# 32 instead of 12 unread matmuls behind the first scores of each small-head attention round

## The chip, the cores and the metric

The kernel runs on one core of one Trainium2 chip. The metric is the device time of one execution in microseconds. Before the change it is 7292.51 us, the median of 3 runs (7268.03 to 7298.66).

## The reference

The kernel computes a chain of eight blocks on `x` of shape 32 x 128 x 128 (32 samples, 128 tokens, 128 channels), with a context of 32 x 77 x 128 and a condition of 32 x 128. The blocks are slot attention, product keys, a transformer block, attention with experts, a recurrent decoder with attention, a mixture of experts, a stack of six transformer layers, and a ternary feed-forward. Two of them hold attention with 16 heads of 8 channels, which is what the changed function computes:

```python
# attention beside the experts, once
attn = jnp.einsum('bqhd,bkhd->bhqk', q, k) / jnp.sqrt(jnp.asarray(hd, x.dtype))
attn = jax.nn.softmax(attn, axis=-1)
attn_out = jnp.einsum('bhqk,bkhd->bqhd', attn, v).reshape(B, S, D)

# six layers: self attention over 128 tokens, cross attention over 77, feed-forward
def _attn(q, k, v, mask):
    scores = jnp.einsum('bqhd,bkhd->bhqk', q, k) / np.float32(np.sqrt(HD))
    scores = jnp.where(mask[:, None, None, :], jnp.float32(-jnp.inf), scores)
    w = jax.nn.softmax(scores, axis=-1)
    return jnp.einsum('bhqk,bkhd->bqhd', w, v)
for i in range(NL):
    ...
    x = x + _attn(q, k, v, src_mask).reshape(B, L, D) @ so_w[i].T      # self
    ...
    x = x + _attn(q, k, v, ctx_mask).reshape(B, L, D) @ co_w[i].T      # cross
    x = x + (jax.nn.gelu(xn @ f1_w[i].T + f1_b[i], approximate=False) @ f2_w[i].T + f2_b[i])
```

## The kernel before, in words

The stages run one after another, with a barrier between them. In each stage every engine has its own program, written out by hand, and the engines meet on semaphores. No planner orders anything: the order of the source is the order of each queue.

Small-head attention is shared by the expert stage and the six layers. It is one pipeline in three parts: `small_tensor` (TensorE), `small_vector` (VectorE) and `small_scalar` (ScalarE). One call of each handles one round, that is all 32 samples. There are 13 rounds: one in the expert stage, and in each of the six layers one of self attention (keys 128) and one of cross attention (keys 77).

For sample u a round goes like this. TensorE writes the scores of all heads (line 190, in layers ahead of it the mask rows of line 174) into four PSUM banks. VectorE takes the maximum over the keys in two halves (line 268) and splits it in two bf16 parts (lines 275 and 276). TensorE turns these peaks by a matmul with the identity (line 198, `turn_peaks`), VectorE spreads them (line 281), and TensorE computes the scores again, now transposed and on top of the spread shift (lines 210 and 214, `again`). ScalarE takes the exponential in two halves (line 310). TensorE multiplies by the values (line 228, `values`), ScalarE copies the result out (line 318), TensorE turns it back (line 236, `flip`), and VectorE divides by the denominators (lines 287 and 288).

TensorE's order in the loop for sample u is: turn the peaks of u, scores of u + 1, values of u - 1, in layers a part of the output projection (`meanwhile`), scores again of u, flip of u - 1. So when a round begins, nothing but `scores(0)` is there to do until VectorE has the peaks of sample 0, and the first value matmuls come only behind the scores of sample 2.

Between `scores(0)` and the loop stands `keep_clock(n, FLAT)` (lines 160 to 164). It issues n matmuls of a 128 x 128 matrix of bf16 ones with 256 moving columns of ones, into the bank `FLAT`, whose first halves are overwritten later by `values`. Nothing reads them, nothing waits for them, and they wait for nothing. They stand in TensorE's queue ahead of `turn_peaks(0)`.

Ahead of a cross round VectorE has a small job that ahead of a self round it has not: `bias_rows(step, f2b[:], f2b_raw[:])` (lines 333 to 342), six small steps that prepare the feed-forward's bias, just before `small_vector`.

Of the kernel before, what the change touches and what calls it, by code (L numbers as in the profile page):

```python
# [67 lines left out]
def build(nc, dram, out):  # L68
    with ExitStack() as ctx:
# [87 lines left out]
        AGAIN, SPARE, FLAT, PEAKS = (0, 4), 2, 6, 7  # L157
        AREA = slice(256, 512)

        def keep_clock(n, bank):  # L160

            for _ in range(n):
                nc.tensor.matmul(ps[:, bank, 0:2 * S].rearrange("p (s k) -> p s k", s=2), ones_b[:],
                                 ones_b[:].unsqueeze(1).broadcast_to([128, 2, S]), start=True, stop=True, skip_group_check=True)

        def small_tensor(pe, first, units, keys, q_of, km_of, vt_of, low_of, ready, ready_values, meanwhile=None, area_free=None):
# [11 lines left out]
            def scores(u):  # L178
                N = first + u
                ready(u)  # L180
                if N >= 1:
                    pe.wait_ge(sem["peaks_ready"], N)
                if low_of:
                    lay_low(u, (2, 3))
                if N >= 2:
                    pe.wait_ge(sem["exp_done"], 2 * N - 3)
                if low_of:
                    lay_low(u, (0, 1))
                for r in range(QUAD):
                    last = nc.tensor.matmul(view(r), q_of(u)[rows(r), :], km_of(u)[rows(r), :, :],  # L190
                                            start=(low_of is None), stop=True, skip_group_check=True)
                last.then_inc(sem["scores_done"], 1)
# [44 lines left out]
                last.then_inc(sem["o_flipped"], 1)  # L237

            scores(0)
            keep_clock(12, FLAT)  # L240
            for u in range(units):
                turn_peaks(u)
                if u + 1 < units:
# [1276 lines left out]
        def stage_attn_experts():  # L1520
            with ExitStack() as st:
# [61 lines left out]
                with nc.Block() as block:  # L1583
# [7 lines left out]
                    def _(pe):  # L1591
# [74 lines left out]
                        def ready_values(u):  # L1666
                            if u % U == 0:
                                pe.wait_ge(sem["spread"], u // U + 1)

                        small_tensor(pe, 0, B, S, lambda u: qr[:, u * S:(u + 1) * S],  # L1670
                                     lambda u: km[:, (u // U) % 2, :, (u % U) * S:(u % U + 1) * S],
                                     lambda u: vt[:, (u // U) % 2, u % U], None, ready, ready_values)
# [741 lines left out]
        def stage_layers():  # L2414
            with ExitStack() as st:
# [130 lines left out]
                with nc.Block() as block:  # L2546
# [43 lines left out]
                    def _(pe):  # L2590
# [67 lines left out]
                        def attend(r, keys, low, m):  # L2658
                            a = attention(r)

                            def ready(u):
                                g = u // U
                                if u % U == 0:
                                    pe.wait_ge(sem["masked_v"], 2 * (a + 1))
                                    pe.wait_ge(sem["masked_a"], (QUAD * NG - 2) * a + QUAD * g + 2)
                                    pe.wait_ge(sem["table_ready"], job(r, g, 0) + 1)
                                if u == 0:
                                    pe.wait_ge(sem["rope_done"], 2 * NG * (a + 1))
                                    pe.wait_ge(sem["xnT_ready"], NG * (r + 1))
                                    pe.wait_ge(sem["v_read"], NG * (a + 1))  # L2670

                            def ready_values(u):
                                if u % U == 0:
                                    pe.wait_ge(sem["spread"], NG * a + u // U + 1)

                            small_tensor(pe, B * a, B, keys, lambda u: qr[:, u * S:(u + 1) * S],
                                         lambda u: km[:, (u // U) % 2, :, (u % U) * keys:(u % U + 1) * keys],
                                         lambda u: vt[:, (u // U) % 2, u % U], lambda u: low[:, u * keys:(u + 1) * keys],
                                         ready, ready_values, during(r, m), area_free(r))
# [562 lines left out]
```

## Time and profile before

| what | value |
|---|---|
| median of 3 runs (lowest, highest) | 7292.51 us (7268.03, 7298.66) |
| profiled execution, its own time | 7288.66 us |
| its span, first to last instruction | 7286.9 us |
| mean granted clock of TensorE | 0.845 |
| TensorE matmuls busy | 6043.0 us, 83% |
| VectorE busy | 4754.2 us, 65% |
| ScalarE busy | 2860.9 us, 39% |
| GpSimd busy | 1028.0 us, 14% |

The profile is of one execution. A share of busy time is a mean over stages with different limits. The granted clock of TensorE has two levels here, 0.5 (1.2 GHz) and 1.0 (2.4 GHz), and a number between is a mean over a stretch. In a timeline, "idle before" is the time in which the engine had nothing running ahead of that instruction, with the instruction that ended the wait.

### The profile page before, as it was taken

The numbers are of one execution on the slowest core, as the hardware profiler recorded it, in microseconds if no ns is written. First come the engines' busy times: TensorE is split into PE (matmuls) and PEld (weight loads), VectorE is DVE, ScalarE is ACT, GpSimd is POOL, SyncE is SP. The second block draws the span as 40 slices with busy tenths as digits, with TensorE's granted clock in tenths as the row PEclk, the third lists the DMA queues.
The fourth block names the chain that finished last, engine by engine and source line by source line (L and its number), as shares of the span: only waits on it lengthen the run. The fifth ranks groups of instructions, "written<-read, shape, count | busy, mean of one in ns | idle before, by whom it ended". The sixth has DMA issues, their size and how long they took to land. (4 is left out here: it accounts for less than half of the span.)

```text
span 7286.9 us, 188420 instructions
## 1 busy us (share of the span) xinstructions
PE 6043.0 (83%) x79720; PEld 4386.4 (60%) x79720; DVE 4754.2 (65%) x16855; ACT 2860.9 (39%) x4942; POOL 1028.0 (14%) x922
## 2 busy tenths in 40 slices
PE   4454568888889788888799798989989989999897
PEld 3343446566667477777677566656666666666565
DVE  6777964555548766666544676676765865765765
ACT  2221124444433411111112255556555554654563
POOL 1113522122110200000000210110111111011101
PEclk7666778999989855555699899999989989999998
DMA  1000000000000000000100000000000000000000
GB/s 35 1 0 3 1 30 1 1 1 1 1 5 2 5 3 3 3 3 3 26 1 1 20 2 2 11 2 2 11 2 7 6 2 11 2 2 7 2 2 15
DMA packets 59222, 43.52 MB, mean 6 GB/s; under 512 B 21577, under 2 KB 54157, under 8 KB 58259
## 3 DMA queue, kind: packets, MB, share of 16 engines
q1 hardware_dynamic: 49849, 26.26, 1.3%
q8 instruction: 628, 10.29, 0.6%
q10 hardware_dynamic: 8538, 5.27, 0.2%
q14 instruction: 207, 1.70, 0.1%
HBM read 29.42 MB, written 2.10 MB: 4 GB/s over the span
## 5 line engine op out<-in xcount | busy, mean ns | idle before, releaser
L268 DVE TENSOR_REDUCE peak<-ps 128x8 f32<-128x1024 f32 (+1 forms) x832 | 817.0, 1024 | 230.9 <-PE ps L190 230.2
L310 ACT ACTIVATE e<-ps,H_lowT_c 77x1024 f32<-77x1024 f32 x384 | 405.1, 1104 | 256.3 <-PE ps L214 256.3
L310 ACT ACTIVATE e<-ps,H_lowT_s 128x1024 f32<-128x1024 f32 x384 | 406.7, 1110 | 238.0 <-PE ps L214 238.0
L228 PEld LDWEIGHTS ps<-e,H_vt 128*32 128x32 f32 (+1 forms) x12288 | 322.8, 113 | 258.5 <-ACT e L310 146.8
L228 PE MATMUL ps<-e,H_vt 128*32 128x128 f32 (+1 forms) x12288 | 437.1, 283 | 23.8 <-DVE xs L288 17.7
L2475 POOL TENSOR_TENSOR H_rstd<-H_veps,neghalf 128x4 f32<-128x4 f32 (+1 forms) x148 | 162.4, 1097 | 2007.6 <-DVE H_veps L2471 2007.6
L214 PE MATMUL ps<-H_qr,H_km 32*128 32x128 f32 (+1 forms) x12288 | 436.7, 279 | 0.0
L214 PEld LDWEIGHTS ps<-H_qr,H_km 32*128 32x128 f32 (+1 forms) x12288 | 412.8, 171 | 15.5 <-issue 3.2
L190 PE MATMUL ps<-H_km,H_qr 32*128 32x512 f32 (+1 forms) x3072 | 403.6, 547 | 0.0
L2166 ACT ACTIVATE F_rz<-F_gsum 128x32 f32<-128x32 f32 x256 | 58.6, 229 | 822.9 <-DVE F_gsum L2111 822.9
L318 ACT ACTIVATE oT<-ps 128x512 f32<-128x512 f32 x416 | 248.4, 597 | 323.3 <-PE ps L228 318.1
L287 DVE RECIPROCAL den<-ps 128x16 f32<-128x16 f32 x416 | 107.2, 258 | 309.5 <-PE ps L236 306.6
L281 DVE TENSOR_TENSOR shift<-ps,own_row 128x512 bf16<-128x512 f32 x416 | 283.4, 681 | 14.6 <-PE ps L198 14.6
L236 PE MATMUL ps<-ident,oT 128*128 128x128 f32 x1664 | 281.6, 293 | 4.9 <-ACT oT L318 4.9
L2021 PE MATMUL ps<-F_hp,F_encW 128*128 128x2 f16 x8192 | 253.9, 165 | 2.2 <-PEq L81 2.2
L2047 PE MATMUL ps<-F_eT,F_ctxp 77*128 77x2 f16 x8192 | 254.0, 166 | 0.0
L2293 PEld LDWEIGHTS ps<-G_w,G_hid 128*128 128x128 f32 x2048 | 238.8, 192 | 20.2 <-issue 18.6
L2047 PEld LDWEIGHTS ps<-F_eT,F_ctxp 77*128 77x128 f16 x8192 | 241.3, 104 | 0.0
L2021 PEld LDWEIGHTS ps<-F_hp,F_encW 128*128 128x128 f16 x8192 | 238.2, 104 | 3.0 <-issue 3.0
L2293 PE MATMUL ps<-G_w,G_hid 128*128 128x128 f32 x2048 | 239.0, 275 | 0.0
L2266 PE MATMUL ps<-G_nT,G_w 128*128 128x512 f32 x512 | 233.3, 600 | 0.0
L1233 PE MATMUL ps<-pT,D_vv 77*64 77x128 f32 (+1 forms) x2048 | 162.4, 308 | 82.9 <-ACT pT L1342 57.0
(633 smaller groups left out, 13932.1 us busy)
## 6 DMA issues: line engine op xcount, KB each, us to landing
H_f<-in_L_xcond_f_w SPq DMA_DIRECT2D x12, 256.0 KB
H_nw<-in_L_xcond_n_w SPq DMA_DIRECT2D x18, 128.0 KB, 2.2
A_cond<-in_cond ACTq DMA_DIRECT2D x1, 2048.0 KB, 11.6
G_w<-in_L_ffn_w SPq DMA_DIRECT2D x8, 256.0 KB
G_w<-in_L_ffn_w ACTq DMA_DIRECT2D x8, 256.0 KB, 7.9
out_x<-x_all SPq DMA_DIRECT2D x1, 2048.0 KB, 8.7
ctx_rows<-in_ctx SPq DMA_DIRECT2D x1, 1232.0 KB
D_wq<-in_L_xcond_attn_wq SPq DMA_DIRECT2D x2, 512.0 KB
```

Of the source, the lines that this page charges most:

```text
L190: last = nc.tensor.matmul(view(r), q_of(u)[rows(r), :], km_of(u)[rows(r), :, :], start=(low_of is None), stop=True, skip_group_check=True)
L214: last = nc.tensor.matmul(ps[0:keys, bank(r), s * S:(s + 1) * S], km_of(u)[rows(r), s, :], q_of(u)[rows(r), :], start=False, stop=True, sk ...
L228: last = nc.tensor.matmul(ps[PAD_COLS * s:PAD_COLS * (s + 1), FLAT, r * S:(r + 1) * S], vt_of(u)[0:keys, QUAD * r + s, :], e[0:keys, half, ...
L236: last = nc.tensor.transpose(ps[:, FLAT, r * S:(r + 1) * S], oT[:, r * S:(r + 1) * S], ident[:, :])
L268: last = nc.vector.tensor_reduce(peak[:, HL * half:HL * (half + 1)], view, AX.X, ALU.max, negate=True)
L281: nc.vector.tensor_tensor(shift[:], ps[:, PEAKS, 0:S].unsqueeze(1).broadcast_to([128, QUAD, S]), own_row[:].unsqueeze(2).broadcast_to([128 ...
L310: nc.scalar.activation(e[0:keys, half, :], ps[0:keys, AGAIN[half]:AGAIN[half] + 2, :].rearrange("p b t -> p (b t)"), ACT.Exp, bias=low(u) ...
L318: nc.scalar.activation(oT[:], ps[:, FLAT, :], ACT.Copy).then_inc(sem["o_read"], 1)
L2021: last = nc.tensor.matmul(scored(k)[:, 2 * j:2 * j + 2], encW[:, i, b, :], hp[:, b, :], start=(i == 1 and j == 0), stop=(i == 0), skip_gro ...
L2047: last = nc.tensor.matmul(attended_bank(k)[:, 2 * j:2 * j + 2], ctxp[:, i, CB * c + j, :], eT[:, c, j, :], start=(i == 1 and j == 0), stop ...
L2266: nc.tensor.matmul(ps[:, bank, :], w1[:, x, c * D:(c + 1) * D], nT[:, g % 2, :], start=True, stop=True).then_inc(sem["proj_done"], 1)
L2293: last = nc.tensor.matmul(per(OUT + m % 2)[:, u, :], hid[:, m % 2, c, u * S:(u + 1) * S], w2[:, x, c, :], start=False, stop=(c == 3), skip ...
```

## The change

The count of unread matmuls ahead of the loop goes from 12 to 32, in all 13 rounds.

```diff
@@ -237,7 +237,7 @@
                 last.then_inc(sem["o_flipped"], 1)
 
             scores(0)
-            keep_clock(12, FLAT)
+            keep_clock(32, FLAT)
             for u in range(units):
                 turn_peaks(u)
                 if u + 1 < units:
```

## Rows read from the trace of the kernel before

**Rows 1.** The page: its head, busy time by engine, TensorE's clock in 40 slices.

```profile
span 7286.9 us, 188420 instructions
...
PE 6043.0 (83%) x79720; PEld 4386.4 (60%) x79720; DVE 4754.2 (65%) x16855; ACT 2860.9 (39%) x4942; POOL 1028.0 (14%) x922
...
PEclk7666778999989855555699899999989989999998
```

**Rows 2.** One line's instructions, line 163: duration in ns, least, median and most.

```profile
L163 PE MATMUL ps<-ones_b x156: 272/273/422, 2286.7 to 6916.5; 128*128 128x256 bf16 x156
```

**Rows 3.** Timelines, heads of cross rounds: start us, duration us, engine, line, operation.

```profile
4881.70 1.31 DVE L338 CAST bias_part<-H_f2b_raw 3x128 bf16<-3x128 f32 x1
...
4882.82 1.49 PE L163 MATMUL ps<-ones_b 128*128 128x256 bf16 x12
...
4884.53 1.51 DVE L268 TENSOR_REDUCE peak<-ps 128x8 f32<-128x616 f32 x2
...
4886.51 0.23 PE L198 MATMUL ps<-ident_b,peak_parts 128*128 128x128 bf16 x1 [2.20 <-DVE peak_parts L276]
...
4893.71 1.94 PE L228 MATMUL ps<-e,H_vt 77*32 77x128 f32 x32
...
5394.82 0.23 PE L198 MATMUL ps<-ident_b,peak_parts 128*128 128x128 bf16 x1 [2.02 <-DVE peak_parts L276]
```

**Rows 4.** Timeline, head of a self round.

```profile
5170.40 1.48 PE L163 MATMUL ps<-ones_b 128*128 128x256 bf16 x12
...
5170.55 2.35 DVE L268 TENSOR_REDUCE peak<-ps 128x8 f32<-128x1024 f32 x2 [1.90 <-PE ps L190]
...
5173.38 0.23 PE L198 MATMUL ps<-ident_b,peak_parts 128*128 128x128 bf16 x1 [1.50 <-DVE peak_parts L276]
...
5179.87 1.08 PE L228 MATMUL ps<-e,H_vt 128*32 128x128 f32 x32
```

**Rows 5.** Timeline, head of the round in the expert stage.

```profile
2286.69 2.74 PE L163 MATMUL ps<-ones_b 128*128 128x256 bf16 x12
...
2289.71 0.23 PE L198 MATMUL ps<-ident_b,peak_parts 128*128 128x128 bf16 x1 [0.28 <-DVE peak_parts L276]
```

**Rows 6.** Windows, whole rounds: from:to, length, busy (count) by engine, clock, DMA.

```profile
2286.69:2452.05 165.36, 142.66 (x2600) 91.59 (x2596) 127.14 (x229) 98.15 (x124) 3.68 (x6) 0.99 0.01 2
4162.79:4338.67 175.88, 162.42 (x2812) 107.09 (x2809) 137.20 (x299) 108.07 (x139) 10.83 (x14) 0.98 0.02 6
4385.81:4547.99 162.18, 146.19 (x2812) 101.19 (x2809) 112.03 (x304) 103.10 (x139) 11.12 (x15) 0.97 0.01 2
4661.89:4835.33 173.44, 159.74 (x2812) 105.49 (x2809) 137.20 (x299) 108.06 (x139) 10.72 (x14) 1.00 0.02 6
4882.82:5053.70 170.88, 156.03 (x2812) 107.91 (x2809) 112.02 (x304) 103.19 (x139) 11.13 (x15) 0.90 0.01 2
5391.31:5562.00 170.69, 156.22 (x2812) 107.91 (x2809) 111.82 (x304) 103.19 (x139) 10.96 (x14) 0.90 0.01 2
5899.59:6072.93 173.34, 159.16 (x2812) 110.26 (x2809) 111.96 (x304) 103.19 (x139) 10.96 (x14) 0.88 0.01 2
```

**Rows 7.** Windows, short stretches at the heads of rounds, same columns.

```profile
4880.00:4887.10 7.10, 3.98 (x46) 2.72 (x44) 6.20 (x13) 0.59 (x1) 2.18 (x3) 1.00 0.00 0
4887.20:4921.10 33.90, 32.75 (x395) 22.06 (x391) 14.50 (x34) 14.82 (x19) 0.61 (x1) 0.50 0.01 2
4170.40:4177.00 6.60, 6.38 (x76) 3.84 (x78) 3.38 (x5) 3.46 (x5) 0.00 (x0) 0.50 0.01 2
2286.30:2289.50 3.20, 3.13 (x16) 1.64 (x12) 2.56 (x4) 0.00 (x0) 0.00 (x0) 0.50 0.00 0
2289.70:2300.00 10.30, 7.52 (x131) 4.64 (x132) 7.48 (x13) 5.01 (x7) 0.00 (x0) 1.00 0.01 2
4392.30:4402.30 10.00, 9.35 (x112) 5.94 (x107) 3.87 (x9) 5.84 (x8) 0.00 (x0) 0.50 0.01 2
```

## The prediction

> **What bounds the kernel now.** I read the page first. TensorE is the busiest engine, 83% of the span, and the clock row shows where it ran at its lower level of 1.2 GHz (0.5) and at 2.4 GHz (1.0) [rows 1]. The changed line runs once at the head of each small-head attention round. The view of that line counts 156 matmuls, 12 in each of 13 rounds, of 273 ns at the median and 422 ns at most [rows 2]. So the change touches 13 places and nothing between them: one round in the attention-with-experts stage (I call it the first round), then self and cross alternating in six layers.
>
> Then the order of work at such a place, by the timeline. In a cross round TensorE writes the scores of sample 0, runs the 12 unread matmuls from 4882.82 and stands idle 2.20 us until VectorE has the peaks. It starts the peak transpose of line 198 at 4886.51, 3.69 us after the first unread matmul. VectorE is late because it still prepares a bias (line 338 and what follows) and begins its peaks only at 4884.53 [rows 3]. In a self round VectorE is free, its two reductions take 2.35 us against 1.51, and the transpose starts at 5173.38, 2.98 us after the first unread matmul, with 1.50 us idle [rows 4]. In the first round the same 12 take 2.74 us, and the transpose comes 3.02 us after their start with only 0.28 us idle [rows 5].
>
> Last, the windows. The nine stretches of [rows 6] are whole rounds, from the first unread matmul to the last output transpose. Self rounds take 173.44 us at clock 1.00, one of six 175.88 at 0.98. (Four more self rounds repeat the row of 173.44.) Cross rounds take 162.18 at 0.97 (the last cross round repeats this row), 170.88 at 0.90 (the fifth of them repeats this row), 170.69 and 173.34 at 0.88. No cross round is without a fall of the clock. The short windows show where: full clock to 4887.10, 0.6 us after the peak transpose, then 0.50 for 33.90 us; in the first cross round 0.50 for 10.00 us from 4392.30, 2.8 us after the transpose [rows 7]. So the attention rounds are bound by TensorE's own time, and six of them lose time at their head to its lower clock.
>
> **What the falls cost.** Two cross rounds differ only in how long the clock was low: (170.88 - 162.18) / (33.9 - 10.0) = 0.364 us lost per us at the lower clock [rows 6, 7]. The third point agrees: clock 0.88 of 173.34 is 41.6 us low, and 158.5 + 0.364 x 41.6 = 173.6. A cross round without a fall would take 162.18 - 3.64 = 158.54 us. The six took 162.18 + 170.88 + 170.69 + 173.34 + 170.88 + 162.18 = 1010.15, against 6 x 158.54 = 951.24: 58.9 us are lost. The one self round with a fall loses 175.88 - 173.44 = 2.4. Together 61.3 us, 0.84% of the kernel.
>
> **The change part by part.** It adds 20 matmuls and 20 weight loads of the same form at each of 13 places: 260 of each. It removes nothing, adds no wait and no DMA. Between the first starts and the last end, 12 of them take 1.49 us at full clock, so one follows the other after (1.49 - 0.27) / 11 = 0.111 us; at the lower clock (2.74 - 0.42) / 11 = 0.211 us [rows 2 to 5]. What is queued behind them on TensorE is the peak transpose; VectorE's spreading of the peaks and all later work of the round wait for it.
>
> - Cross, six places: 32 x 0.111 = 3.55 us from the first start. The transpose starts 3.69 us after it in the round of [rows 3], and 5394.82 - 5391.31 = 3.51 in the third one [rows 3, 6]. VectorE hides all 20. I take 0 (at most 0.04 each). If the clock were low at that time, they would end at 6.75 us and cost 3.1 us each; no cross round shows that.
> - Self, six places: 3.55 against 2.98: 0.57 us each, 3.4 us together.
> - First round: the clock is at 0.50 to 2289.50 and 1.00 from 2289.70 [rows 7]. From 2286.69 to 2289.6, 2.91 / 0.211 = 13.8 matmuls go through, the other 18.2 take 2.0 us, so the transpose starts near 2291.6 instead of 2289.71: 1.9 us.
>
> The added work costs 5.3 us. Bounds: 0 if the peaks came late everywhere, 13 x 20 x 0.211 = 55 us if all of it ran low and nothing hid it.
>
> **What it gives back.** The stretch after the scores in which TensorE does little now ends only with the first value matmuls of line 228. It runs from 4884.31 to 4893.71 in cross (9.4 us, 2.2 of them without any matmul) and from 5171.88 to 5179.87 in self (8.0 us) [rows 3, 4]. The change fills its first part up to the transpose. What stays is 6.5 us in self (5173.38 to 5179.87) and, in cross, about 6.5 - 0.84 = 5.7 us at full clock, as the reductions are 0.84 us shorter. There TensorE still waits for peaks, shifts and the exponential, so falls stay possible. How many? The delay from gap to fall is not fixed (0.6 us and 2.8 us after the transpose, above), so I treat it as chance. For cross I take 1.5 of 6 rounds instead of 6, each at the mean price 58.9 / 6 = 9.8: 14.7 us stay, with ends of 0 and 58.9. For self, the five rounds without a fall are one draw rather than five: they start at equal distances (4661.89, then 5170.40, 508.5 us later [rows 4, 6]), and the one at another distance did fall. Saving some us in each layer breaks that spacing. I take 3 of 6 at 2.4 us: 7.3 us, with ends of 0 and 14.6.
>
> Sum: 61.3 - 14.7 - 7.3 - 5.3 = 34.0 us saved. The profiled execution took 7288.66 us (span 7286.9), 3.85 below the median of the runs shown (7292.51), which is within their spread (7268.03 to 7298.66). 7288.66 - 34.0 = 7254.7.
>
> The Trainium skill bears on whether the gap is the cause. The row shows 2.20 us without a matmul before the fall in cross, and 1.50 us in self rounds that mostly keep their clock [rows 3, 4]. The skill's page "TensorE: Matmul & The Clock Gate", section "Why this matters for your kernels", asks only for the absence of idle gaps longer than any seen here, so by that rule this gap alone would take no clock, and filling it would give none back. By this rule the sum would be rival A's; by the rows of the rounds, which all fall right behind the gap, it is mine. The trace speaks against the rule, since the clock did fall here.
>
> **Rivals.**
>
> A. The clock falls anyway, from the thin work behind the transpose. For: the self round of 175.88 fell although its gap was like its neighbours', and TensorE's part of the 5.7 us is thin in cross. Against: the fall at 4887.10 comes 0.6 us behind the transpose, too early for what follows it to have caused it, and three more cross rounds show a like clock, 0.88 to 0.90 [rows 6, 7]. Then all 58.9 us stay, and only the cost counts, perhaps with a few self falls: 7288.66 + 5.3 = 7294, up to 7306 with five more self falls. About 7296.
>
> B. All falls go. For: the gap is gone, and most self rounds keep the clock with a larger hole than any left in cross. Against: a hole of 6.5 us in self stays. 7288.66 - 61.3 + 5.3 = 7232.7.
>
> C. Slower: the unread matmuls themselves run at the lower clock and hold the transpose. Place: the queue ahead of line 198. Price: 32 x 0.211 = 6.75 us, minus 2.98 (self) or 3.69 (cross): 6 x 3.8 + 6 x 3.1 + 1.9 = 43 us, 7332 if no fall is saved. It decides from the point where the clock is low at the rounds' start. For: so it was in the first round. Against: all twelve others had full clock there.
>
> **How the numbers follow.** My forecast, some falls left, 0.55; A 0.23; B 0.17; C 0.05. The time is that of the forecast, 7254.7. Its own range, with 0 to 3 cross falls and 0 to 6 self falls, is 7233 to 7277. The range for 8 in 10 takes in B and most of A, and 8 us below B, as executions of one kernel lie up to 30 us apart (7268.03 to 7298.66): 7225 to 7296. 0.5% is 36 us, about what a measurement of this kernel can tell from no change; the line is 7256, close to my time. Faster by more than that: B whole, and a good half of the forecast (0.31): 0.48. Slower: C and nothing of A: 0.05. Same: 0.47.
>
> **What would show it.** Right: 416 unread matmuls; the cross transposes still 3.5 to 3.7 us behind the first unread one with under 0.2 us idle; the self ones at about 3.55; cross rounds of about 158.5 us at clock 1.00, with one or two longer. A step is wrong if cross rounds still read 0.90 to 0.97 (the gap was not the cause), if the cross transpose comes later than 3.8 us (VectorE does not hide it), or if self rounds lose far more than 2.4 us each. The forecast as a whole is wrong if the time is above 7280 or below 7225.

## The result, and the profile after

The changed kernel takes 7233.23 us at the median of 4 runs (7224.48 to 7241.79). The kernel before takes 7288.57 us (7268.03 to 7298.66, 4 runs). The ratio is 0.9928, with a 95% interval of 0.9902 to 0.9954: 0.7% faster. The forecast was 7254.7 with a range of 7225 to 7296. The direction was right and the gain was undersized: 34.0 us were forecast, and 55.3 came by the medians. By the two profiled executions it is 7288.66 - 7238.2 = 50.5 us.

The heads of the rounds first, by the timelines of the changed kernel: start, duration, engine, line, operation. They are a cross round, a self round and the first round, and answer to [rows 3], [rows 4] and [rows 5].

```profile
4887.42 3.67 PE L163 MATMUL ps<-ones_b 128*128 128x256 bf16 x32
...
4889.12 1.51 DVE L268 TENSOR_REDUCE peak<-ps 128x8 f32<-128x616 f32 x2
...
4891.10 0.23 PE L198 MATMUL ps<-ident_b,peak_parts 128*128 128x128 bf16 x1
...
5160.85 3.67 PE L163 MATMUL ps<-ones_b 128*128 128x256 bf16 x32
5164.35 0.22 PE L198 MATMUL ps<-ident_b,peak_parts 128*128 128x128 bf16 x1
...
2287.11 5.21 PE L163 MATMUL ps<-ones_b 128*128 128x256 bf16 x32
2292.16 0.22 PE L198 MATMUL ps<-ident_b,peak_parts 128*128 128x128 bf16 x1
```

None of the three transposes on line 198 has idle time ahead of it any more. In cross the transpose starts 3.68 us behind the first unread matmul (3.69 before), so the 20 more are free there. In self it is 3.50 instead of 2.98, in the first round 5.05 instead of 3.02.

The windows over whole rounds, from the first unread matmul to the last output transpose, answer to [rows 6]: length, busy time by engine, clock, DMA.

```profile
2287.11:2455.62 168.51, 146.06 (x2620) 94.33 (x2616) 127.12 (x229) 98.15 (x124) 3.68 (x6) 0.98 0.01 2
4166.97:4340.93 173.96, 161.73 (x2832) 107.36 (x2829) 137.19 (x299) 108.06 (x139) 10.80 (x14) 1.00 0.02 6
4388.09:4549.29 161.20, 147.18 (x2832) 102.57 (x2829) 111.98 (x304) 103.10 (x139) 11.12 (x15) 0.98 0.01 3
4887.42:5046.08 158.66, 144.29 (x2832) 100.59 (x2829) 112.04 (x304) 103.10 (x139) 11.13 (x15) 1.00 0.01 3
5382.50:5540.99 158.49, 144.12 (x2832) 100.58 (x2829) 111.86 (x304) 103.10 (x139) 10.95 (x14) 1.00 0.01 2
6865.76:7026.96 161.20, 147.19 (x2832) 102.59 (x2829) 111.97 (x304) 103.10 (x139) 11.12 (x15) 0.98 0.01 3
```

Four of the six cross rounds now have clock 1.00 and 158.5 to 158.7 us (two rows of them are left out). The other two have 0.98 and 161.20 us. All six self rounds read 173.96 at clock 1.00. The short windows at the heads of two rounds, as in [rows 7]:

```profile
4396.40:4403.10 6.70, 6.70 (x87) 4.57 (x89) 2.05 (x5) 3.46 (x6) 0.00 (x0) 0.50 0.01 2
...
4884.00:4902.00 18.00, 15.32 (x241) 10.39 (x244) 13.37 (x28) 7.39 (x11) 2.65 (x3) 1.00 0.01 2
```

The second stretch is the head of the round in which the kernel before went down for 34 us ([rows 7]); now its clock is 1.00 throughout. The fall in the first cross round comes 4.6 us behind the transpose (4396.4 against 4391.77) and lasts under 7 us.

The balance between the two profiled executions, round by round:

| | before | after | difference |
|---|---|---|---|
| six cross rounds | 1010.1 | 956.9 | -53.2 |
| six self rounds | 1043.1 | 1043.8 | +0.7 |
| first round | 165.4 | 168.5 | +3.1 |
| all else in the span | | | -1.2 |
| span | 7286.9 | 7236.3 | -50.6 |

### The profile page after: what moved, and what is told of

The parts are those of the page before. It is cut to its first block and busy times, and to the rows that moved or that the text cites. A ratio compares the mean times of both kernels' runs of the same rounds, so it can differ in the third digit from the quotient of the medians.

```text
span 7236.3 us, 188940 instructions
## 1 busy us (share of the span) xinstructions
PE 6006.6 (83%) x79980; PEld 4371.1 (60%) x79980; DVE 4753.3 (66%) x16855; ACT 2860.0 (40%) x4942; POOL 1027.8 (14%) x922
## 5 line engine op out<-in xcount | busy, mean ns | idle before, releaser
L228 PE MATMUL ps<-e,H_vt 128*32 128x128 f32 (+1 forms) x12288 | 421.8, 277 | 23.8 <-DVE xs L288 17.8
L214 PE MATMUL ps<-H_qr,H_km 32*128 32x128 f32 (+1 forms) x12288 | 416.0, 270 | 0.0
L214 PEld LDWEIGHTS ps<-H_qr,H_km 32*128 32x128 f32 (+1 forms) x12288 | 393.7, 165 | 13.5 <-issue 0.3
## 6 DMA issues: line engine op xcount, KB each, us to landing
A_cond<-in_cond ACTq DMA_DIRECT2D x1, 2048.0 KB, 13.6
```

The lines of the kernel that those rows point to most:

```text
L214: last = nc.tensor.matmul(ps[0:keys, bank(r), s * S:(s + 1) * S], km_of(u)[rows(r), s, :], q_of(u)[rows(r), :], start=False, stop=True, sk ...
L228: last = nc.tensor.matmul(ps[PAD_COLS * s:PAD_COLS * (s + 1), FLAT, r * S:(r + 1) * S], vt_of(u)[0:keys, QUAD * r + s, :], e[0:keys, half, ...
```

## The experiments

The theory: TensorE does so little between the scores of sample 0 and the peak transpose that its clock falls in every cross round, and the added matmuls there keep it. The rivals: the gain came from the other rounds; it came from where the rounds happen to lie in time; or what counts is idle time, not work.

Falls are counted in the first 50 us of each of the twelve layer rounds, in the one profiled execution of each kernel. "Long" is a stretch of 34 us or more at the lower clock, "short" one of 14 us or less. Nothing lies between in any of them. "Wide" matmuls are the unread ones of 256 columns. The code cuts show the kernel before against the experiment's, that of experiment 6 what it adds to experiment 5.

**1. The additions in the cross rounds alone.**

```diff
-            keep_clock(12, FLAT)
+            keep_clock(32 if keys == CL else 12, FLAT)
```

> 32 unread matmuls in the six cross rounds, 12 in the self rounds and the first round. Theory (the gain is the clock that the cross rounds keep, the additions in the other rounds only cost): the cross rounds read as in the changed kernel, about 158.6 us with at most two at 161.2, the self rounds go back from 173.97 to 173.44 and the first from 168.5 to about 165.4, so 7288.6 - 55 - 6 = about 7228, a little faster than the changed kernel. Rival (self rounds need the filled gap too, now that the rounds start at other distances): some self rounds fall and read 175.9, up to 6 x 2.4 = 15 us back, about 7240. Rival (the gain came from the other rounds): about 7289.

Measured: 7232.13 us (7230.04 to 7245.0, 4 runs), ratio 0.9920 (0.9904 to 0.9937). The time is that of the changed kernel. Cross: none long, five short, one without. Self: none of six fell, with only 12 unread matmuls. The whole gain lies in the cross rounds. I had expected about 7228 us and at most two cross rounds at 161.2; five came, and the profiled execution is longer than the changed kernel's for it (span 7243.2). A cross round with a short fall, the one without, and a self round (from 0.63 us behind its first scores matmul, from where a self round without a fall takes 173.8 us; the windows of self rounds in experiments 3 and 6 start there too):

```profile
4883.07:5044.30 161.23, 147.21 (x2832) 102.57 (x2829) 111.90 (x304) 103.16 (x139) 11.15 (x15) 0.98 0.01 3
6875.28:7033.96 158.68, 144.29 (x2832) 100.59 (x2829) 111.89 (x304) 103.17 (x139) 11.15 (x15) 1.00 0.01 3
4662.06:4835.86 173.80, 160.01 (x2812) 105.40 (x2809) 137.09 (x299) 108.31 (x140) 11.09 (x15) 1.00 0.02 6
```

**2. The additions everywhere but in the cross rounds.**

```diff
-            keep_clock(12, FLAT)
+            keep_clock(12 if keys == CL else 32, FLAT)
```

> 12 unread matmuls in the six cross rounds, 32 in the self rounds and the first round. Theory: the cross rounds keep their falls (162 to 173 us each), the self rounds cost 0.54 more each and the first 3.1, so 7288.6 + 3.2 + 3.1 - 2.4 = about 7292, within 12 us either way as the length of the cross falls varies. Rival (the cross rounds lost their falls because the rounds came to lie at other times, not because their gap was filled): some cross rounds read 158.5, total 7240 to 7270.

Measured: 7269.43 us (7259.9 to 7275.54, 8 runs) against 7288.26 (17 runs), ratio 0.9975 (0.9965 to 0.9986). This misses the 7292 that I expected of my theory, and the time lies in the rival's range, 7240 to 7270; its sign, cross rounds of 158.5 us, did not come. The cross rounds are coded as before and all six still fall, but five of the falls are short. The six take 989.1 us together, 21 less than before. Two of them in the windows of this kernel, each whole round followed by its low stretch:

```profile
4379.59:4542.87 163.28, 147.27 (x2812) 102.00 (x2809) 111.97 (x304) 103.16 (x139) 11.15 (x15) 0.96 0.01 3
5883.76:6057.29 173.53, 159.15 (x2812) 110.16 (x2809) 112.03 (x304) 103.27 (x139) 11.14 (x15) 0.88 0.01 2
...
4383.50:4396.90 13.40, 12.22 (x143) 8.08 (x146) 5.76 (x13) 5.29 (x7) 0.00 (x0) 0.50 0.01 2
5888.70:5929.50 40.80, 39.83 (x476) 27.33 (x478) 17.58 (x42) 18.12 (x24) 0.61 (x1) 0.50 0.01 1
```

In both rounds the same instructions run. The first fell 0.1 us behind its transpose and came back after 13.6 us, the second fell 1.2 us behind it and took 41 us. So the length of a low stretch depends on where in the round it begins, and a change that leaves the cross rounds as they are and only moves them in time can win 19 us.

**3. No unread matmuls.**

```diff
-            keep_clock(12, FLAT)
```

> No unread matmuls in any round. Theory (what TensorE does between the scores and the peak transpose decides): the idle time ahead of the transpose grows to 3.6 us in cross and 2.9 in self, all six cross rounds still fall and most self rounds fall too (175.9 instead of 173.4): 7288.6 + 5 x 2.4 = about 7300, up to 7320 if the low stretches get longer. Rival (12 do nothing at all): 7289, with the self rounds still at 173.4.

Measured: 7287.01 us (7276.04 to 7305.35, 10 runs), ratio 0.9999 (0.9989 to 1.0009). All twelve layer rounds fell, the self rounds too. One of them in the windows, where a round without a fall takes 173.8 us:

```profile
5169.72:5346.63 176.91, 162.18 (x2800) 106.10 (x2797) 137.12 (x299) 108.24 (x140) 11.07 (x15) 0.97 0.02 6
```

The sum is the same nevertheless, since four of the six cross falls were short here: in the profiled executions the self rounds take 16 us more than before and the cross rounds 15 us less. The 12 of the kernel before kept the clock in most self rounds and won nothing in total in this comparison. My 7300 did not come; the rival's time came out, but not its mechanism.

**4. The gap shortened from its other end.** The bias steps of VectorE move from ahead of the cross round into its sample 2; 12 unread matmuls as before.

```diff
                             def pieces(u):
+                                if u == 2 and kind(r) == CROSS:
+                                    bias_rows(step, f2b[:], f2b_raw[:])
                                 if u == B:
...
-                            bias_rows(step, f2b[:], f2b_raw[:])
                             small_vector(dve, step, B * attention(r), B, CL, lambda u: o8[:, u % U, :], during(r))
```

> 12 unread matmuls as before, but VectorE's six bias steps stand no longer ahead of the cross round's first peaks: they run in sample 2 of it. Theory (the wait of TensorE in cross is VectorE's bias work, and the long gap behind the 12 is what takes the clock): the cross transpose starts about 2.1 instead of 3.5 to 3.7 us after the first unread matmul, idle 0.7 instead of 2.2; that alone saves 6 x 1.5 = 9 us less about 1 us per round in sample 2, and the clock is kept in most cross rounds: 7289 - 4 - 45 = about 7240. Rival (only a gap with matmuls in it keeps the clock; a shorter gap is not enough): all six cross rounds still fall, 7280 to 7285.

Measured: 7230.05 us (7221.51 to 7236.53, 4 runs), ratio 0.9914 (0.9898 to 0.9931). The transpose comes 1.55 us earlier in cross, 2.13 us behind the first unread matmul. No fall is long, five are short, one round has none. The head of a cross round, its low stretch, and two whole rounds:

```profile
4877.84 1.48 PE L163 MATMUL ps<-ones_b 128*128 128x256 bf16 x12
4879.97 0.23 PE L198 MATMUL ps<-ident_b,peak_parts 128*128 128x128 bf16 x1 [0.65 <-DVE peak_parts L276]
...
4882.70:4892.70 10.00, 9.35 (x116) 6.06 (x108) 5.20 (x16) 5.70 (x8) 0.00 (x0) 0.50 0.01 2
...
4877.83:5038.48 160.65, 146.19 (x2812) 101.18 (x2809) 111.84 (x305) 103.10 (x139) 11.14 (x15) 0.97 0.01 3
5375.96:5533.37 157.41, 142.37 (x2812) 98.82 (x2809) 111.72 (x305) 103.10 (x139) 11.13 (x15) 1.00 0.01 2
```

Not one matmul was added, and the gain is the same; 6 x 1.55 = 9 us of it are the earlier transposes, less 0.3 us per round in sample 2, and the rest is the clock. I had expected the clock to be kept in most cross rounds, and it fell in five of six; what went is the long falls. So it is the length of the gap that brings them, and VectorE's bias work makes it as long as it is in cross.

**5. Counts fitted to each wait.** The bias moved as in 4, and 19 unread matmuls in cross, 26 in self, 12 in the first round.

```diff
-            keep_clock(12, FLAT)
+            keep_clock(19 if keys == CL else 26 if low_of else 12, FLAT)
```

> The bias steps moved into sample 2 as before, and the unread matmuls fitted to the wait of each kind of round: 19 in cross, 26 in self, 12 in the first round. Theory: the peak transpose is held nowhere (cross 2.77 us after the first scores, self 3.96), cross rounds read 158.0 from their first scores matmul to their end without a fall and 160.4 with a short one, self 174.4, so with no fall 7234.6 - 17.7 = about 7217 and with some falls up to 7228. Rival (the moved bias alone gives all, the count adds nothing): 7230 with four or more cross falls left, as in the kernel with 12.

Measured: 7223.69 us (7213.22 to 7231.47, 4 runs), ratio 0.9903 (0.9882 to 0.9925). Four cross rounds without a fall, two short ones of 3.4 and 6.8 us; no self round fell, and the self transposes are held no longer. It is the lowest time but one, and above the 7217 that I had for no fall at all. Its interval overlaps that of the changed kernel (0.9902 to 0.9954), so that it beats it is likely and not shown.

**6. The thin work behind the transpose filled too.** As 5, with unread matmuls at two more places of each round.

```diff
                 if low_of:
                     lay_low(u, (2, 3))
+                if u == 2:
+                    keep_clock(6, FLAT)
...
                 for r in (2, 3, 0, 1):
+                    if r == 0 and u == 0:
+                        keep_clock(4 if keys == CL else 10, FLAT)
```

> As the fitted kernel, and in each round 4 (cross) or 10 (self and first) unread matmuls between the two pairs of shift rows of sample 0, and 6 more ahead of the wait for the exponential in the scores of sample 2, where TensorE waits anyway. Theory (the falls that are left come from the thin work between the peak transpose and the first values): none of the 12 layer rounds falls, nothing is held by more than 0.1 us, about 7217. Rival (they are not from there): the same one to five short falls as in the fitted kernel, 7220 to 7228.

Measured: 7222.81 us (7216.24 to 7225.49, 4 runs), ratio 0.9902 (0.9882 to 0.9921). None of the twelve layer rounds falls at its head:

```profile
4879.55:5036.97 157.42, 144.26 (x2829) 100.31 (x2826) 111.74 (x305) 103.17 (x139) 11.14 (x15) 1.00 0.01 3
5152.93:5326.98 174.05, 163.40 (x2842) 108.21 (x2839) 137.13 (x299) 108.30 (x140) 11.09 (x15) 1.00 0.02 6
```

That fits falls that come from the thin work, but two of six rounds against none, in one execution each, does not show it. It gives no time over experiment 5: two short falls less save some 3 us, the self rounds pay 0.26 us each, more than the 0.1 I had expected, for six matmuls that hold the scores of sample 2, and the last cross round takes 159.3 us, with a low stretch at its end.

**7. The layers as before, moved in time.**

```diff
-            keep_clock(12, FLAT)
+            keep_clock(12 if low_of else 32, FLAT)
```

> 32 unread matmuls in the first round alone, 12 in all twelve layer rounds: the layers' code is that of the kernel before, only everything from the first round on comes some us later. Theory (the gap makes the clock fall, and where the fall lies in the round decides whether the low stretch is 10 to 14 us or 34 us): all six cross rounds still fall; the number of long ones may change, so anything from 7262 (none long) to 7296 is possible, and the cross rounds read either 162 to 164 or 171 to 174. Rival (the falls hang on the code alone, not on where the rounds lie): four long falls again, 7289 + 3 = 7292.

Measured: 7292.11 us (7275.03 to 7307.23, 10 runs), ratio 0.9998 (0.9981 to 1.0015). All six cross rounds fell, five of them for 34 to 41 us. The time is the one that the rival gave; my theory allowed 7262 to 7296 and so could hardly miss. One move did not turn long falls into short ones, another (experiment 2) did. What they share is the link between place and length. Low stretches of a long and a short fall of this kernel:

```profile
4391.70:4425.60 33.90, 32.95 (x395) 22.04 (x391) 14.54 (x33) 15.33 (x20) 0.61 (x1) 0.50 0.01 1
...
6934.60:6944.60 10.00, 9.35 (x116) 6.34 (x112) 3.70 (x10) 5.43 (x7) 0.00 (x0) 0.50 0.01 2
```

The long one begins 0.8 us behind its transpose, the short one 2.5 us behind it.

**8. Half of the gap filled: 22 in cross, 12 elsewhere.**

```diff
-            keep_clock(12, FLAT)
+            keep_clock(22 if keys == CL else 12, FLAT)
```

> 22 unread matmuls in the six cross rounds, 12 elsewhere: about 1.1 us of the gap stay in cross. Theory (the gain grows as the gap shrinks): no long falls, three to six short ones at 2.5 to 3.7 us each, about 7230 to 7240. Rival (only a gap filled up to the transpose helps): long falls are left, 7255 to 7288.

Measured: 7240.4 us (7239.19 to 7242.15, 4 runs), ratio 0.9927 (0.9909 to 0.9946). TensorE is idle 1.02 to 1.11 us ahead of the cross transposes. All six cross rounds fall, and all are short, four of 6.8 us and two of 10.2. Ten more matmuls bring nearly all that 20 bring. The head of one cross round and its low stretch:

```profile
4880.44 2.58 PE L163 MATMUL ps<-ones_b 128*128 128x256 bf16 x22
4884.13 0.23 PE L198 MATMUL ps<-ident_b,peak_parts 128*128 128x128 bf16 x1 [1.11 <-DVE peak_parts L276]
...
4888.50:4895.10 6.60, 6.50 (x83) 4.62 (x83) 1.85 (x4) 3.32 (x6) 0.00 (x0) 0.50 0.00 0
```

**9 and 10. Many narrow matmuls instead of 20 wide ones.**

```diff
             keep_clock(12, FLAT)
+            if keys == CL:
+                for _ in range(30):        # 80 in experiment 10
+                    nc.tensor.matmul(ps[:, FLAT, 0:16], ones_b[:], ones_b[:, 0:16], start=True, stop=True, skip_group_check=True)
```

> In the six cross rounds 30 unread matmuls of 16 columns instead of 256 follow the 12 unread ones, so that TensorE has instructions in most of the gap but streams little; the other rounds as before. Theory A (what counts is how much TensorE streams there): the idle time ahead of the peak transpose falls from 2.2 us to under 1 us, yet all six cross rounds still fall, several of them for 34 us, and the time stays at 7275 to 7300. Rival B (what counts is that there be no idle gap): the cross rounds read as with 22 full ones, 159 to 163 us, and the time is 7230 to 7245.

> As the last one, with 80 instead of 30 unread matmuls of 16 columns in the cross rounds. 30 of them took 0.90 us and left 1.47 us idle, as long as the idle time of a self round, so the rivals were not yet apart. 80 should take about 2.0 us and leave about 0.4 us idle. Theory A (what counts is how much TensorE streams): all six cross rounds still fall, some for 34 us, 7270 to 7300. Rival B (what counts is that there be no idle gap): short falls or none in cross, 7230 to 7245.

Measured: with 30, 7286.69 us (7266.8 to 7298.15, 10 runs), ratio 0.9997 (0.9979 to 1.0015), three long and three short falls in cross. The 30 left 1.47 us idle, where I had expected under 1. With 80, 7263.04 us (7258.74 to 7267.89, 4 runs), ratio 0.9954 (0.9937 to 0.9970), one long and five short. The head of a cross round with 80, and the longest fall of this kernel:

```profile
4885.72 1.49 PE L163 MATMUL ps<-ones_b 128*128 128x256 bf16 x12
4887.05 2.15 PE L243 MATMUL ps<-ones_b 128*128 128x16 bf16 x80
4889.41 0.23 PE L198 MATMUL ps<-ident_b,peak_parts 128*128 128x128 bf16 x1 [0.22 <-DVE peak_parts L279]
...
5390.50:5431.30 40.80, 39.87 (x476) 27.30 (x478) 17.59 (x42) 18.09 (x24) 0.61 (x1) 0.50 0.01 2
```

TensorE was idle only about 0.2 us ahead of these transposes (0.18 in the round with the longest fall), much less than the 1.1 us of experiment 8, and still a fall of 41 us came, as in none of the six rounds with 22 wide ones. So a long fall needs no idle gap of a microsecond; that it is how much is streamed which matters rests on this one fall and is not shown. The expectation for 80 was met in the fall of all six rounds, but the time came out below its range: its falls lay mostly where they are short. By experiment 2 that much can be place, so how much the narrow ones help is open.

**The falls of all runs side by side**, cross rounds only, six in each profiled execution:

| kernel | ahead of the cross transpose | long | short | none |
|---|---|---|---|---|
| before | 12 wide | 4 | 2 | 0 |
| 2, others only | 12 wide | 1 | 5 | 0 |
| 7, moved | 12 wide | 5 | 1 | 0 |
| 3, none | nothing | 2 | 4 | 0 |
| 9, 30 narrow | 12 wide, 30 narrow | 3 | 3 | 0 |
| 10, 80 narrow | 12 wide, 80 narrow | 1 | 5 | 0 |
| 8, half | 22 wide | 0 | 6 | 0 |
| 4, bias moved | 12 wide, gap 1.55 us shorter | 0 | 5 | 1 |
| 1, cross only | 32 wide | 0 | 5 | 1 |
| changed | 32 wide | 0 | 2 | 4 |
| 5, fitted | 19 wide, bias moved | 0 | 2 | 4 |
| 6, also behind | 19 wide, bias moved, 10 behind | 0 | 0 | 6 |

In the upper six kernels, with the gap open or filled by narrow matmuls, 16 of 36 rounds have a long fall, and none is without a fall. In the lower six, with it filled at least by half with wide ones, or shortened, none of 36 has a long one. The whole times agree, over all executions: none of 96 of the upper six kernels (54 of them of the kernel before) is below 7245.5 us, none of 24 of the lower six above 7245.0. Single kernels of the upper six differ among themselves by place, so it is the two groups that show the gap as the cause, more than any pair of kernels.

The places of the falls say how it works. In the upper six long falls begin at most 1.2 us behind the transpose. In the lower six no fall begins earlier than 2.0 us behind it, and at such places the upper six have short ones alone, too. The filled gap takes away the early falls; it does not make a fall at a given place shorter.

## Why the prediction was right or wrong, point by point

- *What the falls cost.* ([rows 6] has seven of the nine stretches that the prediction speaks of; the other two repeat 170.88 and 162.18.) Right in size: the price without a fall was put at 158.54 us and measured 158.49 to 158.67. The lower clock cost 0.364 us per us; the short falls after the change cost 161.20 - 158.66 = 2.5 us for 6.8 us, 0.37.
- *The added work.* Cross 0: right (3.68 us against 3.69). Self 0.57 each: measured 173.96 - 173.44 = 0.52. First round 1.9: the transpose was held 5.05 - 3.02 = 2.0 us; the other 1.1 us of its 3.1 come from a second fall 5 us behind the transpose, which the sum had not.
- *What it gives back.* This is the step that failed, a term of the sum that was oversized: 14.7 us of cross falls and 7.3 us of self falls were to stay. The two short ones that stayed in cross cost 5 us together, and no self round fell. In cross I had the number about right (1.5 taken; 2 in the changed kernel, 5 in experiment 1) and the price wrong. I gave each remaining fall the mean price of those before, 9.8 us, though [rows 6, 7] already showed two classes, 3.6 us and 12 to 15. With the gap filled the falls began only in the thin work behind the transpose, 4.4 us or more behind it in experiment 1 and 2.0 us or more in experiment 8, and there every one was short. The terms as measured, 61.3 - 5 - 0 and 6.2 us for the self rounds' and the first round's additions, give 50 us, as the profiled executions do (50.5). In self I took 3 of 6, from the argument that five equal rounds are one draw. Self rounds with 12 unread matmuls fell in 6 of 42 (the kernel before and experiments 1, 4, 7, 8, 9 and 10), with 26 or 32 in 1 of 24. Not to call the five independent was sound, and the number drawn from it was too high.
- *The cause.* The gap as the cause of the long falls is shown twice, by filling it (1, 8) and by shortening it (4). That VectorE's bias work sets the wait in cross is shown by 4 as well. What I did not see is that the 58.9 us lost before are no constant of that code: experiment 2 has the same cross rounds, and they lose 21 us less. Against it the changed kernel wins 36 us, not 55. How much of the 55 us is place, from nothing to 19 us, stays open.
- *The rule of the Trainium skill.* In these runs the clock fell behind idle stretches of 2.20 us (kernel before), 1.1 us (experiment 8) and 0.22 us (experiment 10). "TensorE: Matmul & The Clock Gate", section "Why this matters for your kernels", warns of longer idle gaps. The measurements decide, and its result (rival A) did not come.
- *Rival B* was nearest in time, 7232.7. Its mechanism is not what the profile shows, as two cross falls were left. The profiled execution, 7238.2, lies 5.5 us above it, of which these two are 5. That the median came out at rival B's time is the luck of a spread of 17 us (7224.48 to 7241.79).
- *Rival A* fell: the clock does fall behind the transpose with no idle time ahead of it, in five cross rounds of experiment 1, but at a quarter of the price.
- *Rival C*: only the first round ran its unread matmuls at the lower clock, as foreseen.
- *What would show it*: 416 unread matmuls, self transposes at 3.50 us, cross ones at 3.5 to 3.7 us without idle time, all as stated. The interval 7233 to 7277 that I gave the forecast itself has the result at its lower edge.

## What to carry to other kernels

Where TensorE idles for a microsecond or two at the head of a repeated round, look at the granted clock behind that place, not only at the idle time: 2.2 us of idling cost 3.6 to 14.8 us here. Fill the gap up to, and not beyond, the instruction that waits, with a count of its own for each kind of round; or move away what makes it, which saved as much without a single added matmul. And price a remaining fall by where it can still begin, not by the mean of those that are seen.

## What the runs showed of the hardware that was not expected

A low stretch does not last a fixed time under the same work. In the twelve profiled executions the clock, once it had fallen at the head of a cross round, came back after 3.4 to 14 us or after 34 to 41 us and never between, by the place at which the clock fell. In the rounds with 12 wide matmuls and the bias in its old place, with narrow ones behind them or not, the stretch was 13.6 us for a fall 0.1 to 0.4 us behind the transpose, 34 us for 0.6 to 1.0, 41 us for 1.1 to 1.2, 10.2 us for 1.5 to 2.7 and 6.8 us for 4.1 to 4.2. In the kernels with the gap filled or shortened it was 10.2 us for 2.0 to 2.7, 6.8 us for 4.0 to 5.0 and 3.4 us for 6.3. Why it is so stays open; TensorE was busy in 32.75 of the 33.90 us of one such stretch ([rows 7]). A kernel whose time hangs on such places can move by much for little: single runs of the kernel before lay between 7245.5 and 7306.7 us (54 runs), those of each kernel without long falls within 3 to 18 us (4 runs each, which is few).

Unread matmuls of 16 columns followed each other every 0.026 us (2.15 us for 80), those of 256 columns every 0.110 us at full clock (3.67 us for 32).
